# Moving a block inverse, its insertions and the moments within a chunk slot, and gathering expert tokens two blocks ahead

**Profile.** The page is one execution under the profiler, slowest core; times in us unless marked ns, Lnnn a source line. Parts: engine busy times, 40 slices in busy tenths (PEclk is TensorE's granted clock), DMA queues, the critical chain, the costliest instruction groups (busy, mean ns, idle before and its releaser), DMA issues.

```text
span 1360.0 us, 22811 instructions; the slowest of 8 cores (1307.8 to 1360.0 us)
## 1 busy us (share of the span) xinstructions
PE 1057.8 (78%) x8188; PEld 705.1 (52%) x8188; DVE 435.6 (32%) x956; ACT 472.0 (35%) x940; POOL 421.2 (31%) x482
## 2 busy tenths in 40 slices
PE   1536567688777877834989898989888988898995
PEld 1424345455555554523656656565736574657572
DVE  6675746567566445441010010101010101010100
ACT  2226253566545664502322223131403140313130
POOL 3142332228324423003232323232324242424200
PEclk9966877888799899856989898989888988898998
DMA  5641567653961101276359941089957996101000
GB/s 129 124 74 40 74 79 117 101 94 57 130 101 45 46 32 48 55 255 223 120 134 216 197 107 50 1 163 167 175 118 164 168 172 145 48 1 48 1 1 0
DMA packets 49802, 136.65 MB, mean 100 GB/s; under 512 B 23152, under 2 KB 24096, under 8 KB 41504
## 3 DMA queue, kind: packets, MB, share of 16 engines
q0 software_dynamic: 39616, 94.29, 40.2%
q1 hardware_dynamic: 10080, 40.91, 9.8%
HBM read 427.84 MB, written 36.72 MB: 342 GB/s over the span
## 4 chain that ended last, share of the span: by engine, by line
PE 63%; DVE 11%; ACT 9%; issue 8%; another core or an unknown queue 2%; DMA 2%; DVEq 2%; POOL 1%; ACTq 1%; POOLq 0%; SPq 0%
PE pq L911 26%; PE pq L927 21%; PE pq L786 5%; ACT arena L1576 2%; PE pq L880 2%; DMA x2d<-arena 2%; ACT arena L1580 2%; DVE arena L1059 1%; DVE arena L1209 1%; ACT arena L1551 1%; PE pq L940 1%; DVE arena L1259 1%; DVE arena L1201 1%; DVE arena L1221 1%
## 5 line engine op out<-in xcount | busy, mean ns | idle before, releaser
L911 PE MATMUL pq<-arena 128*128 128x256 bf16 x2816 | 339.5, 285 | 47.8 <-ACT arena L1501 33.4
L911 PEld LDWEIGHTS pq<-arena 128*128 128x128 bf16 x2816 | 286.1, 102 | 101.7 <-issue 55.3
L1501 ACT ACTIVATE arena<-pq,arena 128x256 bf16<-128x256 f32 x352 | 164.6, 473 | 466.2 <-PE pq L911 461.8
L927 PE MATMUL pq<-arena 128*128 128x512 bf16 x1408 | 312.8, 382 | 0.0
L927 PEld LDWEIGHTS pq<-arena 128*128 128x128 bf16 x1408 | 138.0, 99 | 161.9 <-issue 5.0
L1404 DVE COPY arena<-pq 128x1024 bf16<-128x1024 bf16 x22 | 15.2, 692 | 542.5 <-PE pq L940 542.5
L441 POOL DMA_INDIRECT arena<-we2t,widx_u x80 | 79.2, 990 | 220.8 <-PE pq L927 215.2
L433 POOL DMA_INDIRECT arena<-we1t,widx_u x80 | 79.8, 997 | 202.9 <-PE pq L911 197.4
L467 POOL TENSOR_TENSOR arena<-arena 128x1024 bf16<-128x1024 bf16 x16 | 31.7, 1978 | 249.0 <-PE pq L719 233.0
L786 PE MATMUL pq<-arena 128*128 128x512 bf16 x256 | 71.4, 430 | 0.1
L1049 DVE TENSOR_TENSOR arena<-pq,arena 128x512 f32<-128x512 f32 x44 | 27.3, 684 | 127.1 <-PE pq L927 127.1
(11 more groups left out here) (220 smaller groups left out, 1410.7 us busy)
## 6 DMA issues: line engine op xcount, KB each, us to landing
arena<-x SPq DMA_DIRECT2D x29, 512.0 KB, 4.3
x2d<-arena SPq DMA_DIRECT2D x16, 513.0 KB, 6.1
w1b<-we1t POOLq DMA_DIRECT2D x16, 512.0 KB, 16.1
w2b<-we2t POOLq DMA_DIRECT2D x16, 512.0 KB, 21.1
arena<-w1b SPq DMA_DIRECT2D x8, 1024.0 KB, 17.9
arena<-w2b SPq DMA_DIRECT2D x8, 1024.0 KB, 18.7
arena<-wwT POOLq DMA_DIRECT2D x1, 2048.0 KB, 21.8
arena<-woT POOLq DMA_DIRECT2D x1, 2048.0 KB, 17.7
```

The lines of the kernel that those rows point to most:

```text
L911: mm = nc.tensor.matmul(pk[i % 3][:, 0:256], k.w1(c)[:, kc, fi * 128:(fi + 1) * 128], k.xhT(b % 2)[:, kc, :], start=(kc == 0), stop=(kc == ...
L927: mm = nc.tensor.matmul(pk[4 + u * 2 + jh][:, 0:512], k.h1(c * 4 + fs)[:, u * 128:(u + 1) * 128], k.w2(c)[:, fs, jh * 512:(jh + 1) * 512], ...
L1501: s.activation(k.h1(f), k.pk[(b * 32 + f) % 3][:, 0:256], AF.Relu, bias=k.be1g(b % 2)[:, f:f + 1]).then_inc(k.sem.s_relu, 1)
```

**Timings so far.**

- time, median of 3: 1361.42 us
- profiled execution, its time: 1361.76 us
- span of its slowest core (core 3): 1360.0 us
- spans of the cores 0 to 3: 1346.9, 1355.0, 1351.0, 1360.0 us
- spans of the cores 4 to 7: 1310.2, 1307.8, 1322.4, 1318.9 us
- TensorE busy over the span: 1057.8 us (78%)
- 171 to 340 us (slots): TensorE, VectorE, ScalarE busy: 125.4, 106.2, 91.4 us, granted clock 0.83
- 366 to 560 us (slots): 153.0, 108.9, 112.5 us, granted clock 0.93
- 560 to 640 us (end of the slots, routing, first gather): 36.3, 29.9, 13.0 us, granted clock 0.66
- 640 to 1360 us (experts): 646.6, 63.9, 185.1 us, granted clock 0.94

**Task.**

```python
# layer 0, H = 8 heads of 128; the reference uses chunks of C = 64, the kernel uses 128
v = (x @ W_write.T) * beta                      # "values"
M = strict_lower((wk * beta) @ wk.T * L_mask)
A = solve_triangular(eye + M, eye, lower=True)  # the block inverse
v = A @ v ;  wk_cumdecay = A @ (wk_beta * dec_exp)
def step(S, inp):                               # scan over the chunks
    attn  = lower(rk_i @ wk_i.T * L_i)
    v_new = v_i - wkcd_i @ S
    o_i   = (rk_i * exp(dec_i)) @ S + attn @ v_new
    S_new = S * exp(dec_last) + (wk_i * dw).T @ v_new
    return S_new, o_i
x = x + (o * gate) @ W_out.T                    # "projection"
# experts: the top one of 4 for each token
top = argmax(x @ Wr + br)
out = relu(x @ We1[top] + be1[top]) @ We2[top] + be2[top]
```

**Patch.** In the slots, the six steps of the inverse of chunk n+1 start right after the new values of chunk n and are woven between masks, state and output; they use the banks 4 and 5, and the 16 matmuls of the values, which used these banks from the first half of the slot on, run after u2 in its second half. VectorE's part y16 becomes a function of its own and VectorE's and ScalarE's orders follow. ScalarE inserts the diagonal blocks of chunk n+2 ahead of the second x2T copy and not at the slot's end. The moments and the reciprocal deviation of tiles 12 to 15 move one slot on, and the transposes for the next four chunks move behind the inverse.

In the experts' part, the two gathers of token rows, the two of biases and the two scatters become single steps: rows of block b+2 are gathered between the weight gathers of the second layer of block b, the biases behind them, and the two scatters stand ahead of the first two weight gathers of the first layer.

```diff
@@ -417,31 +417,45 @@
     eng.drain()
     eng.wait_ge(k.sem.s_idx, 1)
     last_token, last_weight, last_bias = eng.to_reg(2047), eng.to_reg(4095), eng.to_reg(511)
-    gather_tokens(nc, eng, k, dr, 0, last_token, last_bias)
+    for u in range(2):
+        gather_rows(nc, eng, k, dr, 0, u, last_token)
+    gather_bias1(nc, eng, k, dr, 0, last_bias)
+    gather_bias2(nc, eng, k, dr, 0, last_bias)
+    for u in range(2):
+        gather_rows(nc, eng, k, dr, 1, u, last_token)
+    gather_bias1(nc, eng, k, dr, 1, last_bias)
     for b in range(NB):
-        if b + 1 < NB:
-            if b >= 2:
-
-                eng.wait_ge(d_y(k, (b + 1) % 3), 32 * ((b - 2) // 3 + 1))
-            eng.wait_ge(k.sem.s_be2, b + 1)
-            if b >= 1:
-                eng.wait_ge(k.sem.s_relu, 32 * b)
-            gather_tokens(nc, eng, k, dr, b + 1, last_token, last_bias)
         for c in range(8):
+            if b > 0 and c < 2:
+                eng.wait_ge(k.sem.s_h1, 32 * b + 4 * c + 2)
+                eng.wait_ge(k.sem.s_y, 4 * b)
+                scatter_rows(nc, eng, k, out_d, b - 1, c, last_token)
+            if b == 0 and c == 2:
+                eng.wait_ge(k.sem.s_be2, 1)
+                gather_bias2(nc, eng, k, dr, 1, last_bias)
             if b + 1 < NB:
                 eng.wait_ge(k.sem.s_h1, 32 * b + 4 * c + 4)
                 nc.gpsimd.indirect_dma_start(out=k.w1f(c), out_offset=None, in_=dr["we1t"][:], in_offset=rows_at(k.widx_u[:, b + 1, c:c + 1]),
                                              bounds_check=last_weight, oob_is_err=False).then_inc(d_w1(k, c), 16)
-            if c == 0 and b > 0:
-                eng.wait_ge(k.sem.s_y, 4 * b)
-                scatter_tokens(nc, eng, k, out_d, b - 1, last_token)
         for c in range(8):
             if b + 1 < NB:
                 eng.wait_ge(k.sem.s_g2f, 8 * b + c + 1)
                 nc.gpsimd.indirect_dma_start(out=k.w2f(c), out_offset=None, in_=dr["we2t"][:], in_offset=rows_at(k.widx_u[:, b + 1, c:c + 1]),
                                              bounds_check=last_weight, oob_is_err=False).then_inc(d_w2(k, c), 16)
+            if b + 2 < NB:
+                if c in (0, 2):
+                    if b >= 1:
+                        eng.wait_ge(d_y(k, (b + 2) % 3), 32 * ((b - 1) // 3 + 1))
+                    gather_rows(nc, eng, k, dr, b + 2, c // 2, last_token)
+                if c == 5:
+                    eng.wait_ge(k.sem.s_relu, 32 * b + 32)
+                    gather_bias1(nc, eng, k, dr, b + 2, last_bias)
+                if c == 7:
+                    eng.wait_ge(k.sem.s_be2, b + 2)
+                    gather_bias2(nc, eng, k, dr, b + 2, last_bias)
     eng.wait_ge(k.sem.s_y, 4 * NB)
-    scatter_tokens(nc, eng, k, out_d, NB - 1, last_token)
+    for u in range(2):
+        scatter_rows(nc, eng, k, out_d, NB - 1, u, last_token)
     for slot in range(3):
         eng.wait_ge(d_y(k, slot), 32 * ((NB + 2 - slot) // 3))
 
...
@@ -543,8 +561,6 @@
     pe_gates(nc, eng, k, 1)
     pe_xnT(nc, eng, k, 9)
     pe_kT(nc, eng, k, 0)
-    eng.wait_ge(k.sem.d_ww, 16)
-    pe_values(nc, eng, k, 0)
     pe_decay(nc, eng, k, 1)
     for hh in range(2):
         pe_e2(nc, eng, k, 0, hh)
@@ -555,8 +571,10 @@
     pe_y32(nc, eng, k, 0)
     pe_t1u1(nc, eng, k, 0)
     pe_y64(nc, eng, k, 0)
+    pe_u2(nc, eng, k, 0)
+    eng.wait_ge(k.sem.d_ww, 16)
+    pe_values(nc, eng, k, 0)
     pe_ks(nc, eng, k, 0)
-    pe_u2(nc, eng, k, 0)
     pe_rows(nc, eng, k, 1)
     pe_e1(nc, eng, k, 4)
     pe_e1(nc, eng, k, 5)
@@ -569,39 +587,37 @@
         if more:
             pe_kT(nc, eng, k, m)
         pe_vnew(nc, eng, k, n)
+        if more:
+            pe_y16(nc, eng, k, m)
         if n in (2, 6):
             pe_gates(nc, eng, k, n // 4 + 2)
         if more:
-            pe_values(nc, eng, k, m)
+            pe_e2(nc, eng, k, m, 0)
+            pe_t16(nc, eng, k, m)
             pe_sup(nc, eng, k, n)
-            pe_e2(nc, eng, k, m, 0)
             pe_e2(nc, eng, k, m, 1)
+            pe_y32(nc, eng, k, m)
         pe_out(nc, eng, k, n)
         if n in (2, 6):
             pe_decay(nc, eng, k, n // 4 + 2)
         if more:
+            pe_t1u1(nc, eng, k, m)
             pe_qb(nc, eng, k, m, 0)
             pe_qb(nc, eng, k, m, 1)
-            pe_y16(nc, eng, k, m)
+            pe_y64(nc, eng, k, m)
         if n > 0:
             pe_x2T(nc, eng, k, n - 1, 0)
-        if more:
-            pe_t16(nc, eng, k, m)
         pe_proj(nc, eng, k, n, 0)
         if more:
-            pe_y32(nc, eng, k, m)
+            pe_u2(nc, eng, k, m)
         pe_proj(nc, eng, k, n, 1)
-        if more:
-            pe_t1u1(nc, eng, k, m)
         if n > 0:
             pe_x2T(nc, eng, k, n - 1, 1)
         if more:
-            pe_y64(nc, eng, k, m)
+            pe_values(nc, eng, k, m)
             pe_ks(nc, eng, k, m)
         if n > 0:
             pe_router(nc, eng, k, n - 1)
-        if more:
-            pe_u2(nc, eng, k, m)
         if n in (2, 6):
             pe_rows(nc, eng, k, n // 4 + 2)
         for c in e1_chunks(n):
@@ -790,77 +806,77 @@
 
 def pe_y16(nc, eng, k, n):
     eng.wait_ge(k.sem.s_ins, n + 1)
-    pe_clear(eng, k, W3)
+    pe_clear(eng, k, 4)
     m, t = hv(k.mnT[n % 6]), k.tb[n % 2].rearrange("p (h q s) -> p h q s", h=8, q=4)
     for h in range(H):
-        mm = nc.tensor.matmul(k.pk[W3][:, h * 64:(h + 1) * 64].rearrange("p (q s) -> p q s", q=4), m[:, h, :], t[:, h, :, 0:16], start=True, stop=True)
+        mm = nc.tensor.matmul(k.pk[4][:, h * 64:(h + 1) * 64].rearrange("p (q s) -> p q s", q=4), m[:, h, :], t[:, h, :, 0:16], start=True, stop=True)
     mm.then_inc(k.sem.s_y16, 1)
-    k.clear[W3] = (k.sem.s_y16v, n + 1)
+    k.clear[4] = (k.sem.s_y16v, n + 1)
 
...
 def pe_u2(nc, eng, k, n):
     eng.wait_ge(k.sem.s_y64v, n + 1)
     eng.wait_ge(k.sem.s_u1v, n + 1)
-    pe_clear(eng, k, W3)
+    pe_clear(eng, k, 5)
     u, y = hv(k.ub[n % 2]), hv(k.y64)
     for h in range(H):
-        mm = nc.tensor.matmul(k.pk[W3][:, h * 64:(h + 1) * 64], y[:, h, :], u[:, h, 64:128], start=True, stop=True)
+        mm = nc.tensor.matmul(k.pk[5][:, h * 64:(h + 1) * 64], y[:, h, :], u[:, h, 64:128], start=True, stop=True)
     mm.then_inc(k.sem.s_u2, 1)
-    k.clear[W3] = (k.sem.s_u2v, n + 1)
+    k.clear[5] = (k.sem.s_u2v, n + 1)
...
@@ -983,6 +999,7 @@
     dve_attn(nc, eng, k, 0, 1)
     dve_query(nc, eng, k, 0, 0)
     dve_query(nc, eng, k, 0, 1)
+    dve_y16(nc, eng, k, 0)
     dve_t16(nc, eng, k, 0)
     dve_y32(nc, eng, k, 0)
     dve_t1(nc, eng, k, 0)
@@ -997,32 +1014,34 @@
         more = m < NCH
         if n + 10 < NCH:
             dve_xnT(nc, eng, k, n + 10)
+        if more:
+            dve_y16(nc, eng, k, m)
         if n in (2, 6):
             dve_gates(nc, eng, k, n // 4 + 2)
         if more:
+            dve_t16(nc, eng, k, m)
             dve_state(nc, eng, k, n)
-        if n % 4 == 2 and n < 12:
-            dve_transpose_out(nc, eng, k, n // 4 + 1)
+            dve_attn(nc, eng, k, m, 0)
+            dve_y32(nc, eng, k, m)
+            dve_attn(nc, eng, k, m, 1)
         if n in (2, 6):
             dve_logsig(nc, eng, k, n // 4 + 2)
         if more:
-            dve_attn(nc, eng, k, m, 0)
-            dve_attn(nc, eng, k, m, 1)
+            dve_t1(nc, eng, k, m)
+            dve_query(nc, eng, k, m, 0)
+            dve_y64(nc, eng, k, m)
+            dve_query(nc, eng, k, m, 1)
         if n in (2, 6):
             dve_decay(nc, eng, k, n // 4 + 2)
-        if more:
-            dve_query(nc, eng, k, m, 0)
-            dve_query(nc, eng, k, m, 1)
-            dve_t16(nc, eng, k, m)
         if n > 0:
             dve_row_scale(nc, eng, k, n - 1)
+        if n % 4 == 2 and n < 12:
+            dve_transpose_out(nc, eng, k, n // 4 + 1)
+        if n in (1, 3):
+            dve_moments(nc, eng, k, n + 11)
         dve_x2(nc, eng, k, n, 0)
-        if more:
-            dve_y32(nc, eng, k, m)
         dve_x2(nc, eng, k, n, 1)
         if more:
-            dve_t1(nc, eng, k, m)
-            dve_y64(nc, eng, k, m)
             dve_rhs(nc, eng, k, m)
         dve_row_stats(nc, eng, k, n)
         if n in (2, 6):
@@ -1034,7 +1053,6 @@
             dve_transpose_in(nc, eng, k, n // 4 + 1)
         if n in (0, 2):
             dve_stats(nc, eng, k, n + 12)
-            dve_moments(nc, eng, k, n + 12)
     dve_row_scale(nc, eng, k, NCH - 1)
     vector_route(nc, eng, k)
     vector_tokens(nc, eng, k, 0)
...
+def dve_y16(nc, eng, k, n):
+    eng.wait_ge(k.sem.s_y16, n + 1)
+    mask = k.m16.rearrange("p (q s) -> p q s", q=4)[:, None, :, :].broadcast_to([128, 4, 4, 16])
+    for a in (0, 4):
+        op = nc.vector.tensor_tensor(quarters(k.y16)[:, a:a + 4, :, 0:16], quarters(k.pf(4))[:, a:a + 4], mask, ALU.mult)
+    op.then_inc(k.sem.s_y16v, 1)
+
...
 def dve_y64(nc, eng, k, n):
     eng.wait_ge(k.sem.s_y64, n + 1)
-    nc.vector.tensor_copy(hv(k.y64)[64:128, :, 0:64], k.pf(B)[64:128].rearrange("p (h c) -> p h c", h=8)).then_inc(k.sem.s_y64v, 1)
```

(101 more changed lines are left out.)

4 lines of the change are left out of this document (2 added, 2 removed).

**After the run.** New time over old: 0.9498, so faster.

The changed kernel takes 1299.09 us (median of 10) against 1364.52 us; the ratio is 0.9498, 95% interval 0.9454 to 0.9541. In some executions one die runs at a lower granted clock (one of these ten took 1389.37 us, with 0.78 on the cores 0 to 3); all ratios here leave them out. The profiled execution of the changed kernel took 1301.66 us; its slowest core is again core 3, with a span of 1300.1 us against 1360.0.

A forecast was written before the change was run, and what follows sets the result against it. In the slots no engine was full: TensorE was busy 278 of 363 us, the rest waits for VectorE and ScalarE. Slots gain 26 + 24 - 15 = 35 us, experts' part 8 us: 1361 - 35 - 8 = 1318 us, range 1292 to 1350.

The forecast's parts named there:

- 35 us from the slots: Slots: net gain, 26 us at the state update plus 24 us at t16 and y64, less 15 us of new waits.
- 8 us from the experts' part: Experts' part: rows asked for two blocks ahead save 8 us of TensorE's 10.3 us behind gathers queued near weights.
- row wait of 10.3 us that was priced: Experts' part: of TensorE's 29.7 us for gathered rows, 19.4 is the first block and stays; 10.3 us was addressable.
- 26 us from the insertion's move: Slots: state update waits 31.2 us for ScalarE, late from inserting diagonal blocks; moving them returns some 26 us.
- 24 us from the earlier inverse: Slots: t16 waits 26.0 us behind y16's masked copy, y64 4.7 us; putting the copy first returns 24 of 30.7 us.
- 15 us for new waits: Slots' first half: six round trips without projection or values between them cost 1.0 us per slot, 15 us in all.
- The strongest way to the slower side: Slots: all six round trips show, 90 us over 15 slots against 62 + 8 us removed, giving 1381 us; slower had chance 0.04.

**Why the forecast of 1318 us was on the right side but a third too small.**

The forecast was 35 us from the slots and 8 us from the experts' part. Measured on core 3, it was 21.5 us and 38.4 us. The direction was right, and both terms were mis-sized: the first was too large by 13.5 us, the second too small by 30.4 us, and for a reason that the forecast did not name. That the 1299.09 us lie within its range of 1292 to 1350 us is in part luck. With what it did name, the slots' 21.5 us and the 1.1 us of the two long blocks, core 3 would stand at about 1337 us in place of 1300.

**The main cause of the gain is the experts' part: on its own it took the kernel from 1346.1 to 1305.3 us (ratio 0.9692), while the slots on their own gave a ratio of 0.9821.** It removes two losses, and the larger, that of the slowest core, is the burst of transfers at each block's start: 33.5 of the 38.4 us on core 3.

- *The loss that the forecast did not see.* GpSimd issued seven indirect transfers in a row (four gathers, one weight gather, two scatters) at a block's start, just when TensorE and ScalarE hand banks to and fro. On one die the signal of finished matmuls then came late: three relus in a row started 3.0 us apart, the last 6.5 us after its matmuls, TensorE stopped three times for 1.2 to 1.9 us, and the granted clock fell to 0.50 behind these gaps. A plain block took 64.8 us on core 3 and 56.5 on core 5. With the transfers spread over the block core 3 needs 58.5 to 61.2, and its seven plain blocks give 33.5 of the 38.4 us. That the row of transfers does it was shown by taking only the four gathers apart in the kernel before, all still in the first layer: plain blocks fell to 56.5 to 58.0 us on the die with stalls. With the gathers left together and only the scatters moved away they fell to some 59 to 61. The longer the row, the later the relu: seven transfers 6.5 us, five 4.5 us, three at most 2.7 us (whether their number or their bytes count was not separated). The wait for the relu, 33.4 us in 19 pieces, stood in the trace of before, larger than the row wait of 10.3 us that was priced, and was passed over because the relu itself takes 0.47 us and its engine idles.
- *The clock.* Of the 38.4 us, 23.2 are busy time and 15.2 idle time: TensorE's busy time in core 3's experts' stretch fell from 655.6 to 632.4 us for the same matmuls, and the mean granted clock rose from 0.94 to 0.97. From 826.5 to 833.5 us TensorE was busy for 2.1 of 7.0 us, and from 835 to 839 us the granted clock was 0.50, the lower of its two levels (1.2 GHz). The Trainium skill, "TensorE: Matmul & The Clock Gate", section "HAM oscillation — how this bites in real kernels", says that a wait which comes back in every round of a loop makes the clock fall to half in every round, and that this is paid each time. This case agrees: the fall comes behind the three gaps of the block's start, and the blocks of core 3 before have a mean clock of 0.91 to 0.95, against 1.00 in plain blocks of core 5.
- *Late rows: the mechanism was right, the size was that of the wrong core.* The forecast took 8 us of the 10.3 us for which TensorE on core 3 waited for token rows. The row waits went on every core, but on core 3 the two long blocks gained just 1.1 us. There GpSimd now waits for a scatter to land before it may ask for rows, 26.1 us at the longest; 13 transfers pile up behind it, and the late relus that they bring, up to 15.6 us, take the place of the late rows. On the other die the rows were the whole loss: on core 5 three waits of 27.7 us in all, and three blocks longer by 33.8 us, all gone. That die was not the slowest. Its core 6 took 1322.4 us before, so with the slots' 22 us alone it would have stood at about 1300 us (an estimate from these two numbers), level with core 3 now. Asking later is dear: with the gathers only taken apart and still one block ahead, the kernel took 1347.0 us, ratio 0.9977, and a core of the die without stalls waited 61.1 us for rows.
- *The slots: two gains were added that are one.* The forecast took 26 us from the insertion's move and 24 us from the earlier inverse. The insertion's move alone, in the kernel before, gave 24 us (1361.8 to 1338.1, ratio 0.9821, the same as that of all the slots' changes together, measured on another chip); the woven inverse with the insertion at its old place gave as much as both together (experts' start at 608.3 us, against 609.5 with both and 631.0 before). TensorE's idle time in the slots was 112.3 us before, 90.0 with the insertion's move alone, 91.8 with the woven inverse alone and 92.8 with both. Behind the removed waits stands the next limit: in the woven order ScalarE's 5 us of insertion shows up as 21.6 us before the router or, with the insertion at the slot's end, as 21.5 us before y16. With the insertion's move alone it is the old 28.4 us before t16 that stay.
- *Given back.* The forecast allowed 15 us for new waits, because six round trips of the inverse between TensorE and the other engines now stand close together. They are small (9.4 us at t1, 8.0 at t16); the larger ones are the router behind the insertion and the mask's matmuls behind VectorE's transpose copy, 19.2 us in five slots, which the values used to cover (from the order of the code; no run shows it). The first slot also starts 5.4 us later; in the new order the first values stand behind the first inverse.
- *The strongest way to the slower side*, in which all six round trips are exposed at 1.0 us each, 90 us in all, did not happen: of the inverse's steps only t1 and t16 have waits of more than 1 us in total on core 3, 17.4 us together.

**What to carry to other kernels.**

When several waits are removed in one loop, don't add them up: price each move alone, and then ask what the loop waits for next. Read the waits of every core, not of the slowest alone; here two dies lost time to two causes, and a run that cured one of them made the other worse (gathers taken apart, 0.9977). Don't issue a row of indirect transfers while two engines pass a few PSUM banks to each other; put them one by one, or where TensorE waits for nobody.

**What the runs showed of the hardware.**

- TensorE's signal that matmuls are done comes late to ScalarE and to GpSimd while a burst of indirect transfers of this core runs (200 to 430 GB/s for some microseconds), but on one die only. On core 3 before, relus started up to 6.5 us after their matmuls; behind 13 transfers in a row it was 15.6 us. On the other die the same burst costs nothing: 15.00 of 15.00 us busy on core 5, against 9.98 on core 3 (each at the start of a block: length, then busy time of TensorE, its weight loads, VectorE, ScalarE, GpSimd, granted clock, DMA share, GB/s; core 5, then core 3).

```profile
938.00:953.00 15.00, 15.00 (x137) 13.20 (x135) 2.48 (x4) 7.41 (x16) 10.02 (x10) 1.00 0.39 114
```

```profile
821.00:836.00 15.00, 9.98 (x79) 7.87 (x77) 1.95 (x4) 4.52 (x10) 9.01 (x9) 0.89 0.37 111
```

- Which die has it depends on the chip: cores 0 to 3 in the pair of before and after and in the two runs on the insertion, cores 4 to 7 on two other chips. Why it is one die stays open, and so does whether the signal leaves TensorE late or is held on its way. The relu's own time, 0.47 us, does not change.
- The Trainium skill, "TensorE: Matmul & The Clock Gate", section "Seeing it yourself", says that a die on which three cores run dense matmuls is held at 13/16 of the full clock. The traces of before and after differ from it: with all four cores of a die in this part, TensorE 94 to 100% busy on each of them, the granted clock is 1.00 on each from 1180 to 1220 us before and 0.99 to 1.00 from 1050 to 1100 us after, and the measurement decides.
